# A graph layer with attention and a routed FFN on one core: prefetched counts, a reordered projection, shorter sum spreads and merged router products

**Trace summary.** The page is one execution under the profiler, slowest core; times in us unless marked ns, Lnnn a source line. Parts: engine busy times, 40 slices in busy tenths (PEclk is TensorE's granted clock), DMA queues, the critical chain, the costliest instruction groups (busy, mean ns, idle before and its releaser), DMA issues.

```text
span 736.9 us, 11056 instructions
## 1 busy us (share of the span) xinstructions
PE 655.3 (89%) x3781; PEld 560.4 (76%) x3781; DVE 523.7 (71%) x1214; ACT 360.2 (49%) x582; POOL 338.0 (46%) x188
## 2 busy tenths in 40 slices
PE   3999799958999999999999997985079989999998
PEld 2777588847999989998998995563067878887874
DVE  6777868637899898889889884546461966456544
ACT  3321344316889889888888894201013233110340
POOL 3137878445888878877878888400000000000000
PEclk9999999967999999999999998797579999999799
DMA  8999789989854554636272111433340000100003
GB/s 310 381 382 244 166 241 321 242 251 201 179 92 61 85 88 59 109 37 108 37 112 32 1 2 2 107 107 108 124 161 1 1 0 12 54 0 1 1 0 140
DMA packets 103212, 83.96 MB, mean 114 GB/s; under 512 B 70349, under 2 KB 81119, under 8 KB 103174
## 3 DMA queue, kind: packets, MB, share of 16 engines
q1 hardware_dynamic: 33826, 72.54, 33.5%
q0 software_dynamic: 68672, 10.23, 12.3%
q10 hardware_dynamic: 676, 0.69, 0.3%
HBM read 54.85 MB, written 28.24 MB: 113 GB/s over the span
## 4 chain that ended last, share of the span: by engine, by line
PE 68%; DVE 17%; DMA 7%; ACT 4%; issue 3%; SPq 1%; DVEq 0%; ACTq 0%
PE PS L1183 14%; PE PS L1258 12%; PE PS L1284 12%; PE PS L1271 11%; PE PS L1427 6%; DMA krow<-key_scratch 4%; PE PS L1361 3%; DMA cl<-count_scratch 3%; PE PS L1397 3%; DVE key_eq L796 2%; PE PS L1475 2%; PE PS L1325 2%; DVE ctr L996 1%; DVE cl L989 1%; PE PS L1472 1%
## 5 line engine op out<-in xcount | busy, mean ns | idle before, releaser
L494 POOL DMA_INDIRECT count_scratch<-key_val,key_idx x160 | 325.5, 2034 | 95.8 <-DMA count_scratch<-key_val,key_idx 51.4
L898 DVE TENSOR_SCALAR_CACHE_REDUCE sn<-PS,negr 128x1250 f32<-128x1250 f32 x80 | 121.4, 1517 | 32.3 <-PE PS L1258 32.2
L1258 PE MATMUL PS<-ks,qs 128*128 128x512 f32 (+1 forms) x480 | 108.8, 363 | 11.2 <-DVE sn L898 11.2
L591 ACT ACTIVATE pr<-sn,negmax 128x1250 f32<-128x1250 f32 x80 | 107.0, 1338 | 17.5 <-DVE sn L898 17.0
L1271 PE MATMUL PS<-ident,pr 128*128 128x128 f32 x800 | 103.7, 276 | 2.1 <-DVE pt1l L906 1.8
L1258 PEld LDWEIGHTS PS<-ks,qs 128*128 128x128 f32 x480 | 81.4, 195 | 23.6 <-DVE sn L898 12.4
L1271 PEld LDWEIGHTS PS<-ident,pr 128*128 128x128 f32 x800 | 90.2, 142 | 8.5 <-DVE pt1l L906 3.7
L1361 PE MATMUL PS<-ctr,hs_hi 128*128 128x512 f32 (+1 forms) x120 | 42.7, 368 | 27.6 <-DVE ACC L968 27.1
L906 DVE TENSOR_TENSOR pt1l<-PS,pt1h 128x512 fp32r<-128x512 f32 x80 | 62.1, 816 | 2.2 <-ACT pt1h L601 2.2
L601 ACT ACTIVATE pt1h<-PS 128x512 fp32r<-128x512 f32 x80 | 55.2, 702 | 17.3 <-PE PS L1271 15.8
L601 ACT ACTIVATE pt0h<-PS 128x512 fp32r<-128x512 f32 x80 | 55.6, 703 | 16.3 <-PE PS L1271 14.5
(11 more groups left out here) (212 smaller groups left out, 1361.2 us busy)
## 6 DMA issues: line engine op xcount, KB each, us to landing
qs<-q_scratch SPq DMA_DIRECT2D x16, 640.0 KB, 6.1
krow<-key_scratch SPq DMA_DIRECT2D x20, 500.0 KB, 5.9
count_scratch<-zeros POOLq DMA_DIRECT2D x6, 1600.0 KB, 12.9
cl<-count_scratch SPq DMA_DIRECT2D x30, 320.0 KB, 3.4
v_scratch<-VV SPq DMA_DIRECT2D x10, 512.0 KB, 7.2
ks<-k_scratch SPq DMA_DIRECT2D x16, 320.0 KB, 7.0
vs<-v_scratch SPq DMA_DIRECT2D x8, 640.0 KB, 4.0
count_scratch<-key_val,key_idx POOLq DMA_INDIRECT x160
```

The source lines that it names most:

```text
L494: nc.gpsimd.indirect_dma_start(out=c_dram[r], out_offset=bass.IndirectOffsetOnAxis(ap=key_idx[0:EP, c:c + 1], axis=0), in_=key_val[0:EP, c ...
L591: nc.scalar.activation(PR[i % 2][:, 0:T], SN[i % 2][:, :], ACT.Exp, scale=-1.0, bias=negmax[:, i % 2:i % 2 + 1], accum_out=rowsum[:, bass. ...
L898: V.tensor_scalar(SN[i % 2][:, :], ps_flat[:, 0:T], negr[:, bass.ds(g, 1)], None, ALU.mult, ALU.min, accum_out=negmax[:, i % 2:i % 2 + 1]) ...
L1258: last = MM(PS[:, t, 0:w], QS[s][:, part, blk(i % NB)], KS[s][:, c0:c0 + w], start=part == 0, stop=part == 1)
```

**Old kernel.**

| what | us |
|---|---|
| median of 3 runs | 737.88 |
| profiled execution: its time, and its span | 739.2, 736.9 |
| TensorE busy (89% of the span) | 655.3 |
| VectorE busy (71%) | 523.7 |
| ScalarE busy (49%) | 360.2 |
| GpSimd busy (46%) | 338.0 |
| mean granted TensorE clock | 0.933 |
| TensorE busy in 500 to 520, and in 520 to 540 | 8.81, 0.80 |
| longest wait of DVE for a chunk of keys, just before attention | 8.0 |
| TensorE waits for the first scaled scores at the start of attention | 9.1 |

**Task.**

```python
# x [1250, 512]; src, dst [20000]
xn = layernorm(x)
# graph branch: A[src, dst] counts edges (plus self loops), D its degrees
agg = lambda h: segment_sum(dinv[src] * dinv[dst] * h[dst], src)
g = agg(relu(batchnorm(agg(xn @ W1 + b1))) @ W2 + b2)
# attention branch, 8 heads of 64
q, k, v = relu(xn @ WqT + bq), relu(xn @ WkT + bk), xn @ WvT + bv
a = softmax((q @ k.T) / (k.sum(-1) + 1e-6)) @ v
x = x + g + a @ WoT + bo
# routed FFN: top 2 of 64 experts, capacity 512, all experts share w1 and w2
p = softmax(layernorm(x) @ router_w.T); top2 -> gate, kept while pos < 512
x = x + (gelu(layernorm(x) @ w1.T + b1) @ w2.T + b2) * gate
```

**Patch.**

- Five sets of landing buffers for the counts in place of two, so that a load waits for the block five (or, at the end, a few) before it.
- The last chunk of keys gets buffers of its own (`krow_late`, `key_late`), its load is issued after the stores of q and k, and its 8 comparisons are spread over the first steps of attention.
- The inverted row sums are split in two float32r parts and spread by two matmuls where one fp32 matmul was; they are turned before the last values of attention. VectorE no longer adds the projection to ACC: ScalarE copies it to WT (two buffers), and GpSimd adds it, after its last scatter.
- VectorE normalises columns 0 to 1023, does the first four blocks of counts, normalises the rest, and then takes the roots and the other counts in parts.
- The router's high and low weights lie side by side: 8 matmuls a block, four of them 128 columns wide, for 12 of 64. The FFN's second bias is added by one matmul of 33 rows for two of one row.

```diff
...
+        key_late = at("key_late", 110, [P, KCOLS, EP], BF16)
+        krow_late = at("krow_late", 116, [P, KCOLS * EP], F32)
...
+        sums_t = [at("sums_hi", 80, [H, TP], F32R), at("sums_lo", 150, [H, TP], F32R)]
...
-        CL = [[at(f"cl{n}_{r}", 120 + 7.5 * n + 2.5 * r, [P, TP], U16) for r in range(NCOPY)] for n in range(2)]
+        CL_AT = [[120, 122.5, 125], [127.5, 130, 132.5], [135, 137.5, 36], [85, 87.5, 90], [92.5, 95, 97.5]]
+        CL = [[at(f"cl{n}_{r}", CL_AT[n][r], [P, TP], U16) for r in range(NCOPY)] for n in range(5)]
...
-        KEY_QK = [0, 2, 3, 5, 6, 8, 9, 11, 12]
+        KEY_QK = [0, 2, 3, 5, 6, 8, 9, 10, 11]
+        CL_SET = [0, 1, 2, 3, 4, 0, 1, 2, 0, 1]
...
-                for n in range(KEY_V + KEY_QK[j] + 2, min(KEY_V + KEY_QK[j + 1] + 2, NKC)):
+                for n in range(KEY_V + KEY_QK[j] + 2, min(KEY_V + KEY_QK[j + 1] + 2, NKC - 1)):
...
+            sp.wait_ge(w_lo, 4)
+            last_rows = key_flat[(NKC - 1) * KCOLS * EP:NKC * KCOLS * EP]
+            sp.dma_start(krow_late[:, :], row_bcast(last_rows)).then_inc(krow_last, 16)
             load_stack(1, 1, 0)
+            sp.wait_ge(s_ready, 1)
             load_stack(1, 1, 1)
+            sp.wait_ge(s_ready, 3)
             load_values(1, 1)
...
-                if b >= 2:
-                    sp.wait_ge(ct_ready, b - 1)
+                n = CL_SET[b]
+                if n in CL_SET[:b]:
+                    former = max(k for k in range(b) if CL_SET[k] == n)
+                    sp.wait_ge(ct_ready, former + 1)
                 for r in range(NCOPY):
-                    sp.dma_start(CL[b % 2][r][:, :],
+                    sp.dma_start(CL[n][r][:, :],
                                  c_dram[r][b * P * TP:(b + 1) * P * TP, :].rearrange("(p s) a -> p (s a)", p=P)
-                                 ).then_inc(ct_in[b % 2], 16)
+                                 ).then_inc(ct_in[n], 16)
 
...
+            gp.wait_ge(xr_b, NB)
+            for b in range(NB):
+                gp.wait_ge(wo_out, b + 1)
+                nc.gpsimd.tensor_tensor(ACC[:, b, :], ACC[:, b, :], WT[:, b % 2, :], ALU.add).then_inc(acc_done, 1)
...
+            def on_high(t):
+                c0, w = TILES[t]
                 for p in range(NPAIR):
                     act.wait_ge(on_f, NPAIR * t + p + 1)
                     nc.scalar.activation(ON[0][:, p, c0:c0 + w], OP[:, p, c0:c0 + w], ACT.Copy).then_inc(on_hi, 1)
 
-
+            def project_out(b):
+                act.wait_ge(wo_ps, b + 1)
+                if b >= 2:
+                    act.wait_ge(acc_done, b - 1)
+                nc.scalar.activation(WT[:, b % 2, :], PS[:, b % 4 + 4, :], ACT.Copy).then_inc(wo_out, 1)
...
+            act.wait_ge(av_done, NG // 2)
+            on_high(0)
+            on_high(1)
+            act.wait_ge(wo_lo, 1)
+            for b in range(6):
+                project_out(b)
+            on_high(2)
+            project_out(6)
+            project_out(7)
+            act.wait_ge(on_lo, NPAIR * NT)
+            scaled_part(0)
+            project_out(8)
+            project_out(9)
+            scaled_part(1)
...
+            def compare_last(i):
+                c = (NKC - 1) * KCOLS + i
+                if i == 0:
+                    ve.wait_ge(krow_last, 16)
+                cmp = V.scalar_tensor_tensor(key_late[0:EP, i, :], krow_late[0:EP, i * EP:(i + 1) * EP],
+                                             key_pc[0:EP, c:c + 1], later[0:EP, 0:EP], ALU.is_equal, ALU.mult,
+                                             accum_out=key_sum[0:EP, c:c + 1])
+                if i == KCOLS - 1:
+                    cmp.then_inc(key_cmp, 1)
+
...
+                        V.memset(ACC[:, NB - 1, :], 0.0).then_inc(x_pad, 1)
+                    if first(p) and 3 <= i < 3 + KCOLS:
+                        compare_last(i - 3)
+                    if first(p) and i == 3 + KCOLS:
+                        ve.wait_ge(key_cmp, NKC)
+                        index_keys(NKC - 1)
                     if i == 8 and not first(p):
...
             V.reciprocal(rowsum[:, :], rowsum[:, :]).then_inc(rinv_done, 1)
-            pair_sum(NPAIR - 1)
-            ve.wait_ge(o_sum, NPAIR)
+            lo_step(NPAIR - 1, 2 * NB - 1)
+            ve.wait_ge(rt_done, 1)
+            V.tensor_tensor(sums_t[1][:, :], ps_flat[0:H, 0:TP], sums_t[0][:, :].bitcast(F32),
+                            ALU.subtract).then_inc(rt_low, 1)
+            ve.wait_ge(wo_hi, 1)
+            V.tensor_tensor(WO[1][:, :, :], WO_RAW[:, :, :], WO[0][:, :, :].bitcast(F32), ALU.subtract).then_inc(wo_lo, 1)
+            ve.wait_ge(o_sum, NPAIR - 1)
 
...
+            for t in range(2):
+                for p in range(NPAIR):
+                    if t == 0 and p == NPAIR - 1:
+                        pair_sum(p)
+                        ve.wait_ge(o_sum, NPAIR)
+                    normalise(t, p)
+                    if p > 0:
+                        normal_low(t, p - 1)
+                normal_low(t, NPAIR - 1)
+
...
             def add_copies(b):
-                ve.wait_ge(ct_in[b % 2], 16 * NCOPY * (b // 2 + 1))
-                V.tensor_tensor(CL[b % 2][2][:, blk(b)], CL[b % 2][2][:, blk(b)], ident[:, :], ALU.add)
-                V.tensor_tensor(CL[b % 2][0][:, :], CL[b % 2][0][:, :], CL[b % 2][1][:, :], ALU.add).then_inc(ct_sum, 1)
+                c = CL[CL_SET[b]]
+                ve.wait_ge(ct_in[CL_SET[b]], 16 * NCOPY * CL_SET[:b + 1].count(CL_SET[b]))
+                V.tensor_tensor(c[2][:, blk(b)], c[2][:, blk(b)], ident[:, :], ALU.add)
+                V.tensor_tensor(c[0][:, :], c[0][:, :], c[1][:, :], ALU.add).then_inc(ct_sum, 1)
 
             def count(b):
+                c = CL[CL_SET[b]]
                 if b == 7:
-                    ve.wait_ge(wo_lo, 1)
-                    ve.wait_ge(xr_b, NB)
+                    ve.wait_ge(acc_done, NB)
+                    ve.wait_ge(r_ps, NPAIR * NT)
+                if b in (4, 5, 6):
+                    ve.wait_ge(ct_ready, b)
                 ve.wait_ge(ct_sum, b + 1)
-                V.scalar_tensor_tensor(CTR[b][:, :], CL[b % 2][0][:, :], 1.0, CL[b % 2][2][:, :], ALU.mult, ALU.add,
+                V.scalar_tensor_tensor(CTR[b][:, :], c[0][:, :], 1.0, c[2][:, :], ALU.mult, ALU.add,
                                        accum_out=deg[:, b:b + 1]).then_inc(ct_ready, 1)
 
-            ve.wait_ge(av_done, NG // 2)
-            acc_add(0)
-            acc_add(1)
-            add_copies(0)
-            for b in range(NB):
-                if b + 1 < NB:
-                    add_copies(b + 1)
-                if b + 2 < NB:
-                    acc_add(b + 2)
-                count(b)
-                if b + 1 in (C_PARTS[0][1], C_PARTS[1][1]):
-                    part = [e for a, e in C_PARTS].index(b + 1)
-                    roots(part)
-                    scaled_low(part)
+            def counts(b0, b1):
+                add_copies(b0)
+                for b in range(b0, b1):
+                    if b + 1 < b1:
+                        add_copies(b + 1)
+                    count(b)
+
+            counts(*C_PARTS[0])
+            for p in range(NPAIR):
+                normalise(2, p)
+                if p > 0:
+                    normal_low(2, p - 1)
+            normal_low(2, NPAIR - 1)
+            roots(0)
+            counts(*C_PARTS[1])
+            scaled_low(0)
+            roots(1)
+            counts(*C_PARTS[2])
+            scaled_low(1)
             roots(2)
             scaled_low(2)
...
+            V.memset(FB2[:, :].bitcast(F32), 0.0).then_inc(f_lo, 1)
             ve.wait_ge(f_hi, 4)
-            V.tensor_tensor(FB2[1][:, :], fb2_row[:, :], FB2[0][:, :].bitcast(F32), ALU.subtract).then_inc(f_lo, 1)
+            V.tensor_tensor(FB2[32:33, :], fb2_row[:, :], FB2[0:1, :].bitcast(F32), ALU.subtract).then_inc(f_lo, 1)
...
-                link(V.tensor_copy(LG[:, b0:b1, :], PS[:, bank, 0:n * NE].rearrange("p (b e) -> p b e", e=NE)))
+                lg = ps_flat[:, bank * 512:bank * 512 + n * 2 * NE].rearrange("p (b e) -> p b e", e=2 * NE)
+                link(V.tensor_copy(LG[:, b0:b1, :], lg[:, :, 0:NE]))
+                link(V.tensor_tensor(LG[:, b0:b1, :], LG[:, b0:b1, :], lg[:, :, NE:2 * NE], ALU.add))
...
             values(NPAIR - 1, NB - 2, 0)
             transposes(NPAIR - 1, 2 * NB - 1)
             values(NPAIR - 1, NB - 2, 1)
+            pe.wait_ge(rinv_done, 1)
+            for b in range(NB):
+                last = nc.tensor.transpose(ps_flat[0:H, b * P:(b + 1) * P], rowsum[:, b:NG:NB], ident[:, :])
+            last.then_inc(rt_ps, 1)
             values(NPAIR - 1, NB - 1, 0)
             values(NPAIR - 1, NB - 1, 1)
...
-                    MM(PS[:, n % 3, 0:w], head_rows[0:H, blk(p)], sums_t[:, c0:c0 + w], start=True, stop=True).then_inc(r_ps, 1)
+                    MM(PS[:, n % 3, 0:w], head_rows[0:H, blk(p)], sums_t[0][:, c0:c0 + w], start=True, stop=False)
```

(114 more changed lines are left out.)

**Outcome.** Change in run time: -5.5%.

The changed kernel takes 697.19 us (median of 4 runs, 694.14 to 700.10) where the kernel before takes 737.32 (4 runs): a ratio of 0.9452, 95% interval 0.9387 to 0.9517, so about 40 us. The profiled execution took 700.1 us with a span of 698.4; its mean granted TensorE clock is 0.953 (0.933 before).

The account below looks back on a forecast made before the run. The prediction took a serial round of load, adds and permission to bound the kernel between attention and the first aggregation. It summed 737.9 - 36 (counts) - 6.5 (tail) = 695 us, range 685 to 713.

Parts of the forecast that it names:

- serial round: Between attention's end and the first aggregation: load, adds, permission for the next load bind; with five sets a block every 2.7 us.
- The last scatter of edges sets when the counts can be loaded: At the count loads: the last scatter, started at 467.3 us, anchors the new order and does not hang on attention.
- time gained at the start of attention becomes slack: At attention's start: roughly 10 us leave (8.0 us wait for keys, and comparisons behind it) but become slack.
- The scatters' end near 470: Before the count loads: the last scatter, 2.0 us long from 467.3 us, is done near 470; estimate from 471.
- 36 us from the counts: Count loads to first aggregation: first scaled low part at about 501 against 539.2, 38 us earlier, 1 to 2 given back.
- 6.5 us from the tail: Tail: 8 router products a block for 12 and one bias matmul of two take 6.5 us off TensorE's path.
- The way to the slower side: After the last scatter: ten GpSimd adds of 6 us or more end past 530, about 750 us; slower given 0.02.

**Why the prediction was right in its time, and which of its terms were off.**

The forecast was 695 us and the kernel takes 697.2. It was the time before less two savings, 36 us in the loading of the edge counts and 6.5 us in the tail, and rested on these steps:

- **The counts are loaded in a serial round (load a block, add it, permit the next load), and more landing buffers end it: right, and the main cause.** Five sets of landing buffers alone take 23 us off the kernel before (738.1 to 714.9), and the changed kernel with two sets in place of five is 19 us slower (716.1 against 697.2). With two sets DVE added block b+1's copies before finishing block b, while the load of b+1 waited for block b-1, so that a block cost a transfer and the adds one after the other, 7.1 to 7.8 us, and DVE waited for loads for 23.6 us in the kernel before; with five sets the first four blocks come 2.5 us apart.
- **The remaining order is worth less.** Five sets (23) and merged products (9) together make 32 of about 40 us. The other 8 or 9 belong to what was not run apart: DVE's order, the projection's adds on GpSimd, the shorter spread of the row sums. The trace shows where they lie: with five sets alone TensorE waited until 516.3 us for the last add of the projection on DVE; in the changed kernel it starts its scaled blocks at 511.5, while counts are still being made.
- **The last scatter of edges sets when the counts can be loaded, and time gained at the start of attention becomes slack: right.** With the last keys compared ahead of attention again, attention ended 5 us later and the time stayed (697.8). With 8 of 160 scatters left out the kernel took 684.2 us, 13 less (15 by the ratios to the runs before beside it). The gain at attention's start was put at 10 us and is 4 (first scaled scores at 159.1 us, 163.1 before): once DVE need not wait for keys, it waits until 157.3 us for TensorE's key sums. It costs the forecast nothing, because none of it counted.
- **The scatters' end near 470, read from one trace: off in the profiled execution.** The first load goes out at 471.0 us before and at 476.5 in the changed kernel's profile. In the four traces with all scatters and the last keys compared ahead of attention it lies between 470.2 and 474.8, in the three with the late chunk between 473.0 and 476.5. The trace at 470.2 is the changed kernel with the keys put back, and its span (691.7) is shorter by about the same 6 to 7 us. The ranges overlap; whether the late chunk holds up the scatters by some us, or executions differ by that much, is not shown.
- **36 us from the counts: nearly right, 33.6 measured** from the first load to the sixth block of the second graph layer. The first block was there 6.2 us after the first issue where 4 were taken, four blocks were finished after 17.6 us where 15 were taken, and the next three took 10.3 us where 8 were taken. The last goes mostly with GpSimd's adds, whose effect on DVE the sum ignored: against five sets alone, the count instruction's ten calls took 16.8 us for 14.7, the small adds 4.0 for 2.9, the low parts of the scaled blocks 7.9 for 6.9, together 4 us.
- **6.5 us from the tail: the step that was mis-sized, 10.4 between the two traces and 9 by the run with these products alone.** By the chain, the router gives 4.4 (ten blocks at 0.82 us for 1.26) and the bias 2.3, which is the forecast; the rest goes with the granted clock while the last blocks are normalised and routed: 0.89 and then 0.80 before, 0.87 and then 1.00 in the changed kernel, 1.00 in both in the run with the merged products alone. The forecast had no term for it, and why the clock is higher stays open.
- **The way to the slower side, ten GpSimd adds of 6 us or more that hold ScalarE's copies and the eighth count: did not come.** The adds take 1.5 to 2.1 us each, and the last starts at 508.9, before the eighth count at 517.4. They did hold the copies for 12.0 us, 10.1 of them at a stretch until GpSimd came from its scatters to the adds at 473.8, but DVE was waiting for the counts meanwhile.

Two errors thus went against each other: the scatters' end and the counts came out some 8 us worse in the profiled run, the tail 4 better. That the sum came within about 2 us of the median is in part luck; that the savings lie where it looked for them is not.

The main cause of the outcome is the end of the serial round of count loads: 19 to 23 of 40 us, then 9 from the merged products, and the rest from the order around them, which was not taken apart.

**What to carry to other kernels.**

Count the buffers of a pipeline against the consumer's own order: if the consumer touches block b+1 before it frees block b, two buffers do not overlap loading and work, and the engine's chain shows transfer and work in turn (here 19 to 23 us of some 737; only two and five sets were run, so how few are enough is not shown). Before a saving is added to a sum, find what sets the start of the next stage; an engine that is on no chain (here GpSimd's scatters) can be the anchor as soon as the others get faster. More transfers in flight brought nothing here: with at most two blocks of counts under way the kernel took 695.9 us, with up to five 697.2, the same within the noise.

**What the runs showed of the hardware that was not expected.**

**A GpSimd add holds up VectorE.** GpSimd's adds, then DVE's count instructions in the changed kernel (start, us, engine, what):

```profile
500.67 1.77 POOL L533 TENSOR_TENSOR ACC<-ACC,WT 128x512 f32<-128x512 f32 x1 [18.67 <-ACT WT L680]
503.42 1.53 POOL L533 TENSOR_TENSOR ACC<-ACC,WT 128x512 f32<-128x512 f32 x1 [0.98 <-ACT WT L680]
506.35 2.03 POOL L533 TENSOR_TENSOR ACC<-ACC,WT 128x512 f32<-128x512 f32 x1 [1.40 <-ACT WT L680]
```

```profile
501.21 2.58 DVE L1048 SCALAR_TENSOR_TENSOR ctr<-cl,cl 128x1280 fp32r<-128x1280 uint16 x1
...
503.72 1.38 DVE L1037 TENSOR_TENSOR cl<-cl,ident 128x128 uint16<-128x128 uint16 x1
...
505.75 1.48 DVE L1048 SCALAR_TENSOR_TENSOR ctr<-cl,cl 128x1280 fp32r<-128x1280 uint16 x1
...
507.27 2.45 DVE L1048 SCALAR_TENSOR_TENSOR ctr<-cl,cl 128x1280 fp32r<-128x1280 uint16 x1
```

The DVE instruction that starts while a GpSimd add runs is longer by about what is left of that add: 501.21 to 502.44 is 1.23 us, and the instruction takes 2.58 us where 1.48 is its usual time; at 507.27 some 1.11 us are left of an add, and it takes 2.45. One that was already running when the add began (505.75) keeps its 1.48 us. The Trainium skill, page "SBUF — State Buffer", section "SBUF: two separate sides", states this as an exclusive lock on a port pair shared by the two engines, held for the whole instruction, also by a VectorE instruction with two SBUF inputs against a GpSimd one that reads SBUF; the trace agrees for the VectorE instructions that start second (2.58 and 2.45 us for 1.48).

**The burst of count loads runs at about 400 GB/s.** From 484 to 496 us the changed kernel's DMA engines moved 4.80 MB, 400 GB/s, while TensorE was busy for 1.6 us and DVE for 10.6; with two blocks in flight the fourth block was finished no sooner. The Trainium skill, page "DMA: Bandwidth & Descriptors", section "Where 436 GB/s comes from", puts the limit of the ports on the SBUF side at 435 GB/s and says that for transfers between HBM and SBUF the HBM side, about 358 GB/s for a core, binds. The 400 GB/s measured here, with one core at work, stay below the first figure and lie above the second, so the second did not bind here.
